# Graph attention with residual and layernorm: the first and the last tiles of the pipeline in smaller pieces and on two DMA queues

### What does this kernel compute?

```python
def edge_scores(h, a_k):                       # a_k: (128, 1)
    e = einsum('bid,bjd->bij', h * a_k[:, 0], h)
    return leaky_relu(e, negative_slope=0.2)

# x: (8, 1024, 128) f32; adj: (8, 1024, 1024) int32, zeros and ones (1/64 of them ones)
scores = where(adj == 1, edge_scores(x, a_0), -9e15)   # kinds 2 to 4 (a_1 to a_3) the same way
alpha = softmax(scores, axis=-1)
y = x + einsum('bij,bjd->bid', alpha, x)
out = (y - mean(y)) / sqrt(var(y) + 1e-5)              # over the last axis
```

### What was edited?

At the start, the first batch's x comes in two halves on two queues (the first half issued by ScalarE, the second by SyncE), and so does the adjacency of tile 0, whose mask is made by halves. The first batch's split goes piece by piece: tile 0's scores wait for the plain parts in full but for the scaled parts in 128 columns only, and the other scaled columns follow. GpSimd makes the mask of tile 2 before the split of x and not after it. The dummy matmuls that run ahead are 7 and 7, not 6 and 9.

At the end, TensorE adds tile 63's mask as a matmul, so GpSimd has no pass over it, and its merge and exponential follow those of tile 62 directly. The probabilities of tiles 62 and 63 are transposed into the two score buffers in `ps_edge` and split by halves; gathers 61 and 63 go into `ps_prep`. Tiles 62 and 63 are normalised one by one on VectorE, the last quad is stored in three parts (one issued by ScalarE), and SyncE reads the flag before its last waits for stores. In the batches behind the first only numbers of semaphores differ.

The diff, without semaphore declarations and repeated renames:

```diff
-WARM_UP = 6
-WARM_GAP = 9
+WARM_UP = 7
+WARM_GAP = 7
...
             sp.dma_start(adj_in[:, s, :], adjg[g]).then_inc(adj_loaded[s], 16)
+        def load_first_half(eng, k):
+            h = slice(k * Q, (k + 1) * Q)
+            eng.dma_start(x_raw[:, 0, h, 0:D], xd[0, :, h, :]).then_inc(first_loaded[k], 16)
+        def load_first_adj(eng, k):
+            c = slice(k * BANK, (k + 1) * BANK)
+            eng.dma_start(adj_in[:, 0, c], adjg[0][:, c]).then_inc(first_adj_loaded[k], 16)
...
             act.activation(hT[:, b % 2, 0, half], prep_place(h), ACT.Copy, scale=X_SCALE)
-            if h == 0:
-                act.wait_ge(factor_ready, 1)
...
         def prepare_rest(dve, h):
...
             half = slice(k * BANK, (k + 1) * BANK)
-            dve.wait_ge(prep_high_ready, h + 1)
+            dve.wait_ge(prep_high_ready, h - 1)
...
                                      op0=ALU.mult, op1=ALU.subtract).then_inc(hT_ready, 1)
+        def first_part(first, end):
+            h = first // BANK
+            return prep_place(h)[:, first - h * BANK:end - h * BANK]
+        def first_high(act, kind, first, end):
+            scale = X_SCALE if kind == 0 else a_factor[:, 0:1]
+            return act.activation(hT[:, 0, kind, first:end], first_part(first, end), ACT.Copy, scale=scale)
+        def first_rest(dve, kind, first, end):
+            scale = X_SCALE if kind == 0 else a_factor[:, 0:1]
+            return dve.scalar_tensor_tensor(hT[:, 0, kind + 1, first:end], first_part(first, end), scale,
+                                            hT[:, 0, kind, first:end], op0=ALU.mult, op1=ALU.subtract)
...
                                        hT[:, b % 2, part, :]).then_inc(pair_landed[b % 2], 16)
+        def make_first_mask(pool, k):
+            c = slice(k * BANK, (k + 1) * BANK)
+            pool.wait_ge(first_adj_loaded[k], 16)
+            return pool.tensor_scalar(mask[:, 0, c], adj_in[:, 0, c], -1.0, NO_EDGE, ALU.add, ALU.mult)
         def make_mask(pool, g):
-            pool.wait_ge(adj_loaded[g % ADJ_SLOTS], 16 * (g // ADJ_SLOTS) + 16)
+            pool.wait_ge(adj_loaded[g % ADJ_SLOTS], 16 * (g // ADJ_SLOTS + (1 if g % ADJ_SLOTS else 0)))
...
         def masked_on_pe(g):
-            return N if g < PLAIN else PE_MASKED
+            return N if g < PLAIN or g == G - 1 else PE_MASKED
...
             z = ps_edge[:, g % 2, :]
-            pe.wait_ge(hT_ready, 2 * b + 2)
+            if g == 0:
+                pe.wait_ge(first_tile_ready, 1)
+            else:
+                pe.wait_ge(hT_ready, 2 * b + 2)
...
         def merge(dve, g):
-            if g < PLAIN:
+            if masked_on_pe(g) == N:
...
                                      pT_hi[:, g % 2, :], op0=ALU.mult, op1=ALU.subtract).then_inc(lo_ready, 1)
+        def last_transposes(pe, g):
+            pe.wait_ge(probs_ready, g + 1)
+            pe.wait_ge(scores_ready, g + 1)
+            for k in range(2):
+                for j in range(k * Q, (k + 1) * Q):
+                    last = pe.transpose(ps_edge[:, g % 2, j * P:(j + 1) * P], probs[:, g % ROW_SLOTS, j * P:(j + 1) * P],
+                                        ident[:, :])
+                last.then_inc(last_pT_ready, 1)
+        def last_high(act, g, k):
+            half = slice(k * BANK, (k + 1) * BANK)
+            act.wait_ge(last_pT_ready, 2 * (g - G + 2) + k + 1)
+            act.wait_ge(pv_ready, g - 1)
+            act.activation(pT_hi[:, g % 2, half], ps_edge[:, g % 2, half], ACT.Copy, scale=P_SCALE).then_inc(last_hi_ready, 1)
+        def last_rest(dve, g, k):
+            half = slice(k * BANK, (k + 1) * BANK)
+            dve.wait_ge(last_hi_ready, 2 * (g - G + 2) + k + 1)
+            dve.scalar_tensor_tensor(pT_lo[:, g % 2, half], ps_edge[:, g % 2, half], P_SCALE, pT_hi[:, g % 2, half],
+                                     op0=ALU.mult, op1=ALU.subtract).then_inc(last_lo_ready, 1)
+        def gather_place(g):
+            return ps_prep if g in (G - 3, G - 1) else ps_out
...
                     pe.wait_ge(pair_landed[b % 2], 32 * ((b + 1) // 2))
-            pe.wait_ge(lo_ready, g + 1)
-            if g >= 1:
+            place = gather_place(g)
+            if g < G - 2:
+                pe.wait_ge(lo_ready, g + 1)
+            if g >= G - 2:
+                pe.wait_ge(y_ready, g - 1)
+            elif g >= 1 and g != G - 3:
...
             for j in range(T):
+                if g >= G - 2 and j % Q == 0:
+                    pe.wait_ge(last_lo_ready, 2 * (g - G + 2) + j // Q + 1)
-                pe.matmul(ps_out[:, 0:D + 1], pT_hi[:, g % 2, pj], x_pair[:, b % 2, j, D:2 * D + 1],
+                pe.matmul(place[:, 0:D + 1], pT_hi[:, g % 2, pj], x_pair[:, b % 2, j, D:2 * D + 1],
...
         def _(sp):
             sp.dma_start(a_0[:, :], a_all[0]).then_inc(a_0_loaded, 16)
-            for k in range(2):
-                h = slice(k * Q, (k + 1) * Q)
-                sp.dma_start(x_raw[:, 0, h, 0:D], xd[0, :, h, :]).then_inc(first_loaded[k], 16)
-            for g in range(4):
+            load_first_half(sp, 1)
+            load_first_adj(sp, 1)
+            for g in range(1, 4):
...
             sp.wait_ge(out_ready, QUADS)
-            sp.dma_start(outq[QUADS - 1][:, 0:3, :], y_out[:, 1, 0:3, :]).then_inc(last_stored[0], 16)
-            sp.wait_ge(last_out_ready, 1)
-            sp.dma_start(outq[QUADS - 1][:, 3, :], y_out[:, 1, 3, :]).then_inc(last_stored[1], 16)
+            sp.dma_start(outq[QUADS - 1][:, 0:2, :], y_out[:, 1, 0:2, :]).then_inc(last_stored[0], 16)
+            sp.wait_ge(last_out_ready, 2)
+            sp.dma_start(outq[QUADS - 1][:, 3, :], y_out[:, 1, 3, :]).then_inc(last_stored[2], 16)
...
             sp.wait_ge(out_stored[1], 16 * (QUADS // 2 - 1))
-            for k in range(2):
+            general_needed = needs_general(sp)
+            for k in range(3):
                 sp.wait_ge(last_stored[k], 16)
-            with sp.If(needs_general(sp)):
+            with sp.If(general_needed):
...
             scale_first_x(pool)
-            make_mask(pool, 0)
+            make_first_mask(pool, 0)
+            make_first_mask(pool, 1).then_inc(mask_ready, 1)
             make_mask(pool, 1)
+            make_mask(pool, 2)
...
                 rest_first_x(pool, k)
-            make_mask(pool, 2)
...
                     shifts(pool, g // Q - 1, g - Q - 3, Q)
-                if g + 3 < G:
+                if g + 3 < G - 1:
...
                     make_mask(pool, g + 5)
-            inverse_std(pool, QUADS - 1, G - Q, 3)
-            shifts(pool, QUADS - 1, G - Q, 3)
-            inverse_std(pool, QUADS, G - 1, 1)
+            inverse_std(pool, QUADS - 1, G - Q, 2)
+            shifts(pool, QUADS - 1, G - Q, 2)
+            inverse_std(pool, QUADS, G - 2, 1)
+            inverse_std(pool, QUADS + 1, G - 1, 1)
...
                     edges(pe, g + 3)
-                if g + 1 < G:
+                if g + 1 < G - 2:
                     transposes(pe, g + 1)
+                elif g + 1 < G:
+                    last_transposes(pe, g + 1)
...
         def _(act):
-            for h in range(2):
-                prepare_high(act, h)
+            load_first_half(act, 0)
+            load_first_adj(act, 0)
+            act.wait_ge(prepT_ready, 1)
+            first_high(act, 0, 0, BANK)
+            act.wait_ge(factor_ready, 1)
+            first_high(act, 2, 0, P).then_inc(first_high_ready, 1)
+            act.wait_ge(prepT_ready, 2)
+            first_high(act, 0, BANK, N).then_inc(first_high_ready, 1)
+            act.wait_ge(first_rest_ready, 1)
+            first_high(act, 2, P, BANK).then_inc(first_high_ready, 1)
+            act.wait_ge(first_tile_ready, 1)
+            first_high(act, 2, BANK, N).then_inc(first_high_ready, 1)
...
                     slope(act, g + 3)
-                if g + 1 < G:
+                if g + 1 < G - 2:
                     split_high(act, g + 1)
-                if g + 2 < G:
+                elif g + 1 < G:
+                    for k in range(2):
+                        last_high(act, g + 1, k)
+                if g + 2 < G - 1:
                     exponentials(act, g + 2)
+                if g + 3 == G - 1:
+                    exponentials(act, g + 3)
...
                         done.then_inc(out_ready, 1)
-            for s in range(G - Q - 3, G - 1):
+            for s in range(G - Q - 3, G - 2):
                 done = normalise(act, s // Q, s)
-                if s in (G - Q - 1, G - 2):
+                if s in (G - Q - 1, G - 3):
                     done.then_inc(out_ready, 1)
+            act.wait_ge(last_out_ready, 1)
+            act.dma_start(outq[QUADS - 1][:, 2, :], y_out[:, 1, 2, :]).then_inc(last_stored[1], 16)
...
             dve.tensor_reduce(faults[:, 3 * G:3 * G + 1], a_0[:, :], axis=AX_X, op=ALU.max, apply_absolute_value=True)
-            for h in range(2):
-                prepare_rest(dve, h)
+            dve.wait_ge(first_high_ready, 1)
+            first_rest(dve, 0, 0, BANK)
```

(62 more changed lines are left out.)

### What does the profiler show before the change?

One profiled execution on the slowest core, in us unless ns is written; L12 is line 12 of the kernel. 1 busy time (PEld: TensorE's weight loads), 2 busy tenths in 40 slices (PEclk: granted clock), 3 DMA queues, 4 the chain that ended last, 5 costly groups with the idle time before them and its releaser, 6 DMA issues.

```text
span 259.6 us, 6785 instructions
## 1 busy us (share of the span) xinstructions
PE 244.3 (94%) x2519; PEld 188.2 (73%) x2519; DVE 221.6 (85%) x460; ACT 233.8 (90%) x289; POOL 220.7 (85%) x189
## 2 busy tenths in 40 slices
PE   7879999999999999999999999999999999999862
PEld 4347877877787778877877877778778777887651
DVE  0558998989989898998989899899989999898863
ACT  3499988999999999999999999999999999999881
POOL 3558789899898998899899988999998998999712
PEclk9999999999999999999999999999999999999999
DMA  5998436946594956868486756948488645901013
GB/s 126 377 351 326 133 147 180 195 142 220 163 211 158 270 172 169 203 185 256 111 240 185 206 167 201 220 150 247 157 208 201 169 156 151 174 3 39 6 33 92
DMA packets 41554, 46.07 MB, mean 177 GB/s; under 512 B 16944, under 2 KB 33328, under 8 KB 41520
## 3 DMA queue, kind: packets, MB, share of 16 engines
q1 hardware_dynamic: 41520, 45.62, 61.7%
HBM read 37.75 MB, written 4.19 MB: 162 GB/s over the span
## 4 chain that ended last, share of the span: by engine, by line
PE 56%; DVE 17%; ACT 17%; issue 6%; DMA 1%; POOL 0%; POOLq 0%; SPq 0%; ACTq 0%; DVEq 0%
PE ps_edge L434 19%; PE ps_trans L491 18%; DVE pT_lo L506 8%; ACT pT_hi L500 8%; PE ps_out L526 6%; PE ps_out L523 6%; PE ps_out L525 6%; DVE neg_scores L469 3%; ACT probs L479 3%; ACT sloped L457 2%; DVE hT L366 2%; DVE hT L364 2%; ACT hT L354 2%; DMA x_raw<-in_x 1%; DVE y L537 1%
## 5 line engine op out<-in xcount | busy, mean ns | idle before, releaser
L418 POOL TENSOR_TENSOR sloped<-sloped,mask 128x1024 f32<-128x1024 f32 x61 | 130.3, 2135 | 18.3 <-ACT sloped L457 17.1
L506 DVE SCALAR_TENSOR_TENSOR pT_lo<-ps_trans,pT_hi 128x1024 f16<-128x1024 f32 x64 | 78.3, 1223 | 23.9 <-ACT pT_hi L500 22.2
L434 PE MATMUL ps_edge<-hT 128*128 128x512 f16 x384 | 93.3, 379 | 1.7 <-DVE hT L366 1.0
L523 PE MATMUL ps_out<-x_pair,pT_hi 128*128 128x129 f16 x512 | 89.9, 220 | 1.4 <-DVE y L537 1.4
L526 PE MATMUL ps_out<-x_pair,pT_lo 128*128 128x129 f16 x512 | 89.9, 220 | 0.0
L525 PE MATMUL ps_out<-x_pair,pT_hi 128*128 128x128 f16 x512 | 89.8, 219 | 0.0
L469 DVE CUSTOM_DVE_ANT_0 neg_scores<-ps_edge,sloped 128x1024 f32<-128x1024 f32 x64 | 77.7, 1213 | 4.1 <-ACT sloped L457 3.6
L457 ACT ACTIVATE sloped<-ps_edge 128x1024 f32<-128x1024 f32 x64 | 66.1, 1033 | 11.7 <-PE ps_edge L434 6.3
L491 PEld LDWEIGHTS ps_trans<-ident,probs 128*128 128x128 f32 x512 | 56.1, 141 | 25.1 <-ACT probs L479 22.4
L479 ACT ACTIVATE probs<-neg_scores,row_min 128x1024 f32<-128x1024 f32 x64 | 73.9, 1154 | 0.1
L491 PE MATMUL ps_trans<-ident,probs 128*128 128x128 f32 x512 | 67.2, 274 | 5.6 <-DVE pT_lo L506 5.6
(11 more groups left out here) (49 smaller groups left out, 104.9 us busy)
## 6 DMA issues: line engine op xcount, KB each, us to landing
adj_in<-in_adj SPq DMA_DIRECT2D x64, 512.0 KB, 3.8
out<-y_out SPq DMA_DIRECT2D x15, 256.0 KB, 4.3
x_raw<-in_x SPq DMA_DIRECT2D x7, 512.0 KB, 5.1
x_raw<-in_x SPq DMA_DIRECT2D x2, 256.0 KB, 3.1
x_pair<-hT SPq DMA_TRANSPOSE x14, 4.5
out<-y_out SPq DMA_DIRECT2D x1, 192.0 KB, 2.0
a_cols<-in_a SPq DMA_DIRECT2D x4, 0.5 KB, 5.2
out<-y_out SPq DMA_DIRECT2D x1, 64.0 KB, 1.7
```

Of the source, the lines that this page charges most:

```text
L418: pool.tensor_tensor(sloped[:, g % 2, c:N], sloped[:, g % 2, c:N], mask[:, g % MASK_SLOTS, c:N], ALU.add).then_inc(masked_ready, 1)
L434: last = pe.matmul(z[:, c:c + BANK], hT[:, b % 2, kind, rows], hT[:, b % 2, m, c:c + BANK], start=start, stop=stop)
L506: dve.scalar_tensor_tensor(pT_lo[:, g % 2, :], ps_trans[:, :, :].rearrange("p t d -> p (t d)"), P_SCALE, pT_hi[:, g % 2, :], op0=ALU.mult, ...
L523: pe.matmul(ps_out[:, 0:D + 1], pT_hi[:, g % 2, pj], x_pair[:, b % 2, j, D:2 * D + 1], start=(j == 0), stop=False)
```

### What were the times without the change?

| what | value |
|---|---|
| median of 3 runs | 261.44 us (261.31 to 261.57) |
| profiled execution's own time | 261.39 us |
| its span | 259.6 us |
| granted TensorE clock, mean | 0.999 of full speed |
| busy: PE, ScalarE, VectorE, GpSimd | 94%, 90%, 85%, 85% |
| one 128x1024 `split_high` / `split_rest` | 1025 ns / 1223 ns, mean of 64 |
| one 128x1024 `add_mask` on GpSimd | 2135 ns, mean of 61 |
| last store of 64 KB, issue to landing | 1.7 us |

### What happened to the run time?

Change in run time: -1.5%.

The changed kernel took 257.56 us (median of 5 runs, 256.98 to 258.83) against 261.44 us, a ratio of 0.9853 (95% interval 0.983 to 0.9876): 3.9 us faster. The forecast was 258.0 us in a range from 256.7 to 259.7.

The account below looks back on a forecast made before the run. The prediction took all engines as coupled tile by tile between the ends, so gains at both ends add: 1.0 us at the start plus 2.0 and 0.4 us at the end, 3.4 us, giving 258.0 us, range 256.7 to 259.7.

Parts of the forecast that it names:

- The end's terms: At the end: 2.0 us from an earlier gather of tile 63 and 0.4 us from the earlier flag read.
- Nothing changes between the ends, a shift of the first scores carries through: Between the ends: engines stay coupled tile by tile, so a shift of the first scores reaches the end and gains add.
- 2.0 us from the earlier gather of tile 63: At the end: own buffers, halved splits and no GpSimd pass start that gather near 250.75 instead of 252.81: 2.0 us.
- The tail behind it keeps its length: After the gather of tile 63: the single-tile tail to the store at 256.77 us stays as long as before.
- 0.4 us from reading the flag before the store lands: At the very end: reading the flag before the last store's landing saves an estimated 0.4 us.
- 1.0 us at the start: At the start: scores could begin 1.3 us earlier, but tile 0's mask, brought perhaps 1 us forward, limits this to 1.0 us.
- The way to a slower end: ScalarE's load behind its table load delays x 0.8 us, tile 63's merge cancels the halves' gain: 262.2 us; slower, chance 0.06.

Follow-up runs that it names:

- the end alone: The kernel before with all of the changed end, including the earlier flag read, and nothing of the new start: 258.39 us, ratio 0.9881.
- the start alone: The kernel before with the loads, staged split and dummy matmuls of the changed one, and the end as before: 260.36 us, ratio 0.9977.

### Why was the prediction right, and where its terms were off?

The time (258.0 us forecast, 257.56 measured) and the way the ends add were right. The end's terms, 2.4 us together, were too small: it gave 3.1 us. The start's term, 1.0 us, rested on a wrong limit, and that it fits the median is luck.

**Main cause.** The rebuilt end makes three quarters of the gain. With the end alone the kernel took 258.39 us against 261.46, 3.07 us less; with the start alone 260.36 us, 1.10 us less. The sum, 4.17 us, is close to the 4.12 us of the changed kernel on its second chip (257.19 against 261.31) and the 3.88 us on its first. At the end it is the last tile's path that became shorter: from the second split of tile 62 to the gather of tile 63 (the matmuls with x) it took 3.93 us before and 1.35 us after.

**"Nothing changes between the ends, a shift of the first scores carries through": right.** In eight profiles whose first scores lie between 7.84 and 9.81 us, span less first scores was 250.3 us twice with the old end and 247.1 to 247.5 us five times with the new one; the eighth, with the flag read last, had 248.1.

**"2.0 us from the earlier gather of tile 63": mis-sized, 2.6 us.** Counted from the first scores, that gather began 2.62 us sooner. The second split of tile 62 ended at the same moment in both kernels, 239.60 us after the first scores before the change and 239.56 after it; all of the gain lies behind it. Before, the transposes of tile 63 waited for that split, and the gather for the whole second split of tile 63 (until 252.40 us) and for the residual of tile 62 (until 252.66). Now the transposes run beside the split of tile 62, 1.07 us sooner counted from the first scores, the gather starts while the second split of tile 63 still runs, and it follows gather 62 back to back. TensorE's idle 1.37 us before the old gather were thus mostly a wait for the splits; what the shared `ps_out` added is 0.4 us at most. How much own buffers, halved splits and the mask on TensorE give each was not tried apart.

**"The tail behind it keeps its length": wrong by 0.24 us.** From that gather to the last store it was 4.20 us against 3.96 (254.92 - 250.72 and 256.77 - 252.81). Tile 62's small steps on VectorE, from 251.63 us, now lie between the gather and tile 63's residual, which starts 2.02 us behind the gather's start and not 1.63 us.

**"0.4 us from reading the flag before the store lands": right in kind, 0.5 us.** Last store to end of span fell from 2.83 to 2.08 us. With only the order of the read put back it was 2.60 us. So the order gives 0.52. About 0.2 us more come from the last store, which landed in 1.5 us and not 1.7; the prediction had no term for that, and why it lands sooner was not tried.

**"1.0 us at the start": the size right for the median (1.10), the reason wrong.** The prediction put the pieces of tile 0 near 8.0 us, 1.3 us sooner, and then made tile 0's mask the limit. The pieces came as forecast: in the profile of the start alone they were complete at 8.05 us. But the mask, made by halves, was complete at 8.37 us in the changed kernel's profile, and no one waited for it. What held the scores were the dummy matmuls behind the second half of x. That half was issued at 1.20 us and took 4.8 us, so its transposes began at 6.03 us and not at 5.08. With all first loads in order on one queue both halves were there by 5.0 us, the scores began at 7.84 us, the mask was complete at 8.22 us and the kernel took 256.92 us, against 257.56 and 257.19 us for the changed one on two chips (the intervals overlap). The Trainium skill, "DMA: Bandwidth & Descriptors", section "Issuing engines are not separate DMA queues", says that DMAs started by several engines interleave on the same 16 DMA engines and that this saves only issue time. The traces agree as far as they go: the first half was issued 0.47 us earlier than before (0.74 against 1.21), but took 3.6 us, and its transposes began at 4.49 us and not at 4.20.

**What the prediction did not have: the clock.** The late half opens a pause in TensorE's work before the dummy matmuls. Where TensorE still ran at 1.2 GHz at that moment, the seven dummies took 3.03 us and the scores began at 9.81 us, later than in the kernel before; where it had reached 2.4 GHz they took 1.67 us and the scores began at 8.20 to 8.27 us, with x no earlier. With two dummy matmuls in the pause, in a run that was still at 1.2 GHz when it came to it, the seven took 1.69 us and the scores began at 8.74 us. That is one profile of each late case; the times fit it. With the start alone, four runs of twelve were 1.2 to 2.1 us above the other eight. In the changed kernel the worst of five runs was 1.69 us above the best, with the two dummies added 0.66 us, while the median stayed (257.19 and 257.14 us). So the start's gain in the changed kernel swings between about +1.1 and -0.5 us by the moment at which the clock rises; its first profile caught the loss. Its median run, with a span of 255.8 us, lies between: less 247.2 us that puts its first scores near 8.6 us (an estimate; that run has no trace).

**The way to a slower end** named in the prediction (x held up by ScalarE's table load, and an inserted merge that eats the gain) did not come about: ScalarE issued its load at 0.74 us and the table load followed at 1.78 us, and merge and exponential of tile 63 slipped in between the splits without using up the gain. x did come late, but for the reason above.

### What carries over to other kernels?

At both ends of a pipeline, price the path from the first score and to the last store in the timeline; here, with the middle unchanged, a shift at either end came through to within 0.4 us. For the last tile, list every wait on its predecessor: buffers of its own and halved pieces together took 2.6 us out of its path, where the tiles before it kept their pace. Before first loads are spread over two queues, ask which other loads will run beside them: here it paid to issue them in order of need. TensorE should have work, if only dummies, without a pause until its clock is up.

### What did the runs show of the hardware?

- The dummy matmuls begin at 1.18 us in all eight profiles, but the higher TensorE clock came at very different moments: at about 4.2 us (end alone), before 4.6 us (start alone), during the transposes that began at 5.01 us (one queue), at about 6.4 us, in the second of nine dummies (kernel before), and only in the last of seven dummies, begun at 9.50 us, in the run that paused 0.46 us while still at 1.2 GHz. A pause of 0.75 to 0.78 us at 2.4 GHz cost nothing of it.
- The granted-clock column prints 1.00 in all these stretches; the two levels show in the pace of the matmuls, 512 columns in 0.43 us or in about 0.22 us. The Trainium skill, "TensorE: Matmul & The Clock Gate", section "Wait — 56ns, not 53.3ns?", gives 426.7 and 215.7 ns from start to start for these two; the traces agree.
- The kernel before has the same uncertainty, only smaller: two kernels with its start had first scores at 8.86 and at 9.34 us, with first transposes of 0.70 and 1.09 us, and 17 runs of it on one chip lay between 261.05 and 262.42 us.
